# Four seams of a fused network kernel: loops written out, GpSimd given a share, statistics one group later

### What does this kernel compute?

```python
x = x + _layernorm(_L0_attn_ref(_layernorm(x), ...))    # seam n0 adds, and makes the next layernorm
x = x + _layernorm(_L0_ffn_ref(_layernorm(x), ...))     # seam n1
x = x + _layernorm(_L1_attn_ref(_layernorm(x), ...))    # seam n2
x = x + _layernorm(_L1_ffn_ref(_layernorm(x), ...))     # seam n3, then the output is stored

def _layernorm(x, axis=-1, eps=1e-05):
    m = jnp.mean(x, axis=axis, keepdims=True)
    v = jnp.var(x, axis=axis, keepdims=True)
    return (x - m) / jnp.sqrt(v + eps)
```

### What does the change do?

The norm of groups 3 and 7 and the addition of groups 2 and 6 go to GpSimd. The other additions stay on VectorE. VectorE takes the statistics of group g-1 after the addition of group g. The single counters `normed` and `added` become one semaphore per group. All loops of the seam are written out with constant indices. The write of Y goes to VectorE (even tiles, 16), ScalarE (8) and GpSimd (8). The stores wait for their own group's semaphore.

```diff
-            normed, added, stat_done, y_made = sem(tag + "_normed"), sem(tag + "_added"), sem(tag + "_stat"), sem(tag + "_y")
-            stored = sem(tag + "_stored")
+            normed = [sem(f"{tag}_normed_{g}") for g in range(NT // GROUP)]
+            added = [sem(f"{tag}_added_{g}") for g in range(NT // GROUP)]
+            stat_done, y_made, stored = sem(tag + "_stat"), sem(tag + "_y"), sem(tag + "_stored")
+            NG = NT // GROUP
+            POOL_NORMS = [g for g in range(NG) if g % 4 == 3]
+            POOL_ADDS = [g for g in range(NG) if g % 4 == 2]
+            def add(e, g):
+                e.wait_ge(normed[g], GROUP)
+                e.tensor_tensor(group(X, g), group(X, g), group(Z, g), ALU.add).then_inc(added[g], 1)
...
                 @block.vector
                 def _(e):
                     norm.vector(e)
-                    with e.Fori(0, NT // GROUP) as i:
-                        e.wait_ge(normed, i * GROUP + GROUP)
-                        k = bass.ds(i * GROUP, GROUP)
-                        e.tensor_tensor(X[:, k, :], X[:, k, :], Z[:, k, :], ALU.add).then_inc(added, 1)
-                        if not final:
-                            wait_alone(e, added, i + 1)
-                            for t in range(GROUP):
-                                k = bass.ds(i * GROUP + t, 1)
-                                e.bn_stats(flat(STAT[:, k, :]), flat(X[:, k, :])).then_inc(stat_done, 1)
+                    for g in range(NG + 1):
+                        if g < NG and g not in POOL_ADDS:
+                            add(e, g)
+                        if g and not final:
+                            e.wait_ge(added[g - 1], 1)
+                            for k in range((g - 1) * GROUP, g * GROUP):
+                                e.bn_stats(STAT[:, k, :], one(X, k)).then_inc(stat_done, 1)
...
                     if into_y:
-                        with e.Fori(0, NT // GROUP) as i:
-                            for t in range(1, GROUP):
-                                k = bass.ds(i * GROUP + t, 1)
-                                e.tensor_scalar(flat(Y[:, k, :]), flat(X[:, k, :]), RSTD[:, k], NMR[:, k], ALU.mult, ALU.add).then_inc(y_made, 1)
+                        for k in range(NT):
+                            if k % 8 in (0, 2, 4, 6):
+                                e.tensor_scalar(one(Y, k), one(X, k), RSTD[:, k:k + 1], NMR[:, k:k + 1], ALU.mult, ALU.add).then_inc(y_made, 1)
...
                     norm.scalar(e)
-                    with e.Fori(0, NT // GROUP) as i:
-                        for t in range(GROUP):
-                            k = bass.ds(i * GROUP + t, 1)
-                            e.activation(flat(Z[:, k, :]), flat(Z[:, k, :]), ACT.Identity, scale=RSTD[:, k], bias=NMR[:, k])\
-                             .then_inc(normed, 1)
+                    for g in range(NG):
+                        if g not in POOL_NORMS:
+                            for k in range(g * GROUP, (g + 1) * GROUP):
+                                e.activation(one(Z, k), one(Z, k), ACT.Identity, scale=RSTD[:, k:k + 1], bias=NMR[:, k:k + 1]).then_inc(normed[g], 1)
...
+                @block.gpsimd
+                def _(e):
+                    e.wait_ge(norm.nmr, 1)
+                    for g in range(NG):
+                        if g in POOL_NORMS:
+                            for k in range(g * GROUP, (g + 1) * GROUP):
+                                e.tensor_scalar(one(Z, k), one(Z, k), RSTD[:, k:k + 1], NMR[:, k:k + 1], ALU.mult, ALU.add).then_inc(normed[g], 1)
+                    for g in POOL_ADDS:
+                        add(e, g)
+                    if into_y:
+                        e.wait_ge(norm.nmr, 2)
+                        for k in range(NT):
+                            if k % 8 in (3, 7):
+                                e.tensor_scalar(one(Y, k), one(X, k), RSTD[:, k:k + 1], NMR[:, k:k + 1], ALU.mult, ALU.add).then_inc(y_made, 1)
```

More of the change, by code:

```diff
@@ L244, in seam, with group, one @@
         def seam(tag, Z, into_y=False, final=False):
-            normed, added, stat_done, y_made = sem(tag + "_normed"), sem(tag + "_added"), sem(tag + "_stat"), sem(tag + "_y")
-            stored = sem(tag + "_stored")
+            normed = [sem(f"{tag}_normed_{g}") for g in range(NT // GROUP)]
+            added = [sem(f"{tag}_added_{g}") for g in range(NT // GROUP)]
+            stat_done, y_made, stored = sem(tag + "_stat"), sem(tag + "_y"), sem(tag + "_stored")
             norm = Norm(tag)
+            NG = NT // GROUP
+            POOL_NORMS = [g for g in range(NG) if g % 4 == 3]
+            POOL_ADDS = [g for g in range(NG) if g % 4 == 2]
+            def group(t, g):
+                return t[:, g * GROUP:(g + 1) * GROUP, :]
+            def one(t, k):
+                return t[:, k, :]
+            def add(e, g):
+                e.wait_ge(normed[g], GROUP)
+                e.tensor_tensor(group(X, g), group(X, g), group(Z, g), ALU.add).then_inc(added[g], 1)
             with nc.Block() as block:
@@ L285, in _ @@
                     if into_y:
[L286 to L289, removed]
+                        for k in range(NT):
+                            if k % 8 in (1, 5):
+                                e.activation(one(Y, k), one(X, k), ACT.Identity, scale=RSTD[:, k:k + 1], bias=NMR[:, k:k + 1]).then_inc(y_made, 1)
+                @block.gpsimd
[9 more added lines that the diff above has]
+                        e.wait_ge(norm.nmr, 2)
+                        for k in range(NT):
+                            if k % 8 in (3, 7):
+                                e.tensor_scalar(one(Y, k), one(X, k), RSTD[:, k:k + 1], NMR[:, k:k + 1], ALU.mult, ALU.add).then_inc(y_made, 1)
                 @block.sync
@@ L293, in _ @@
                     if final:
[L294 to L297, removed]
+                        for c in range(NG):
+                            e.wait_ge(added[c], 1)
+                            e.dma_start(ov[:, c * GROUP:(c + 1) * GROUP, :], group(X, c)).then_inc(stored, 16)
+                        e.wait_ge(stored, 16 * NG)
         Win, Wx = sb("m_win", [P, 2 * DIN]), sb("m_wx", [P, CH, DTR + 2 * NST])
```

### What does the profiler show before the change?

One profiled execution on the slowest core, in us unless ns is written; L12 is line 12 of the kernel. 1 busy time (PEld: TensorE's weight loads), 2 busy tenths in 40 slices (PEclk: granted clock), 3 DMA queues, 4 the chain that ended last, 5 costly groups with the idle time before them and its releaser, 6 DMA issues. The chain is left out here.

```text
span 2113.5 us, 44750 instructions
## 1 busy us (share of the span) xinstructions
PE 1636.0 (77%) x11768; PEld 1217.4 (58%) x11768; DVE 1675.7 (79%) x4420; ACT 1396.8 (66%) x4344; POOL 1149.4 (54%) x1560
## 2 busy tenths in 40 slices
PE   3888888881899999796999998866666666666476
PEld 2666666660566666583666666664455455555365
DVE  4887777775899998545999996656699999999744
ACT  2988788884687777634777876546755555555545
POOL 1665565661577767104776764000189899999500
PEclk9999999995899999997999999988888888889788
DMA  5000000000000000000000000000233444334001
GB/s 157 18 2 2 2 2 2 1 2 0 1 1 0 0 0 1 1 0 0 2 0 0 0 0 2 1 0 4 86 139 142 152 144 153 145 139 159 20 12 40
DMA packets 28876, 80.90 MB, mean 38 GB/s; under 512 B 6868, under 2 KB 19264, under 8 KB 20416
## 3 DMA queue, kind: packets, MB, share of 16 engines
q1 hardware_dynamic: 28736, 79.44, 10.6%
HBM read 76.81 MB, written 2.62 MB: 38 GB/s over the span
## 5 line engine op out<-in xcount | busy, mean ns | idle before, releaser
L1571 PE MATMUL ps<-Y,ident 128*128 128x256 f32 x1024 | 293.0, 445 | 164.8 <-POOL Y L1455 98.9
L1571 PEld LDWEIGHTS ps<-Y,ident 128*128 128x128 f32 x1024 | 222.7, 225 | 231.4 <-POOL Y L1455 111.8
L760 POOL TENSOR_SCALAR w_probs<-w_probs,w_sum 128x192 f32<-128x192 f32 (+1 forms) x512 | 244.5, 496 | 190.8 <-DVE w_sum L894 190.6
L1497 ACT ACTIVATE ps<-m_dt,m_A 128x255 f32 (+1 forms) x512 | 213.3, 462 | 202.0 <-DVE ps L1528 134.3
L442 POOL TENSOR_SCALAR a_probs<-a_probs,a_sum 128x256 f32<-128x256 f32 x512 | 243.3, 495 | 168.2 <-DVE a_sum L544 168.0
L1449 POOL TENSOR_TENSOR Y<-m_bcb,m_du 128x1024 f32<-128x1024 f32 x128 | 301.1, 2369 | 31.2 <-PE ps L1571 30.5
L811 ACT ACTIVATE w_probs<-w_scores,w_min 128x192 f32<-128x192 f32 (+1 forms) x512 | 212.2, 417 | 100.5 <-DVE w_min L888 99.5
L483 ACT ACTIVATE a_probs<-a_scores,a_min 128x256 f32<-128x256 f32 x512 | 253.6, 501 | 19.2 <-DVE a_min L538 19.2
L538 DVE CUSTOM_DVE_ANT_0 a_scores<-ps,a_dist 128x256 f32<-128x256 f32 x512 | 186.5, 420 | 58.2 <-PE ps L622 32.5
L750 POOL TENSOR_TENSOR w_rs<-w_qk,w_xpos 128x256 f32<-128x256 f32 x256 | 207.3, 840 | 33.0 <-DVE w_qk L864 30.6
L1528 DVE TENSOR_TENSOR_SCAN ps<-ps,Y 128x1024 f32<-128x1024 f32 x96 | 219.7, 2289 | 3.1
(11 more groups left out here) (181 smaller groups left out, 3848.8 us busy)
## 6 DMA issues: line engine op xcount, KB each, us to landing
m_bcb<-m_bc_rows SPq DMA_DIRECT2D x64, 1024.0 KB, 4.6
X<-in_x SPq DMA_DIRECT2D x4, 512.0 KB, 6.6
out_x<-X SPq DMA_DIRECT2D x8, 256.0 KB, 2.3
w_qkv<-in_wqkv SPq DMA_DIRECT2D x2, 768.0 KB, 4.5
a_copies_in<-in_copies SPq DMA_DIRECT2D x1, 1024.0 KB, 7.2
g_w<-in_w SPq DMA_DIRECT2D x2, 341.0 KB
a_rope<-in_rope SPq DMA_DIRECT2D x1, 512.0 KB, 3.8
w_wo<-in_wo SPq DMA_DIRECT2D x2, 256.0 KB, 4.9
```

The costliest lines, as they stand in the source:

```text
L760: e.tensor_scalar(pr, pr, SM[:, m, s, j:j + 1], 1.0, ALU.mult, ALU.mult).then_inc(S["n_ready"], 1)
L1497: e.activation(decay(k)[:, n * SEQ + 1:(n + 1) * SEQ], DT[:, ch, bass.ds(i, 1), 1:SEQ].rearrange("p a s -> p (a s)"), ACT.Exp, scale=A[:, ...
L1571: ins = e.matmul(ps[:, ABANK + m, ch * SEQ:(ch + 1) * SEQ], ident[:, :], HB[:, k % NH, n, :], start=(k == 0 and n == 0), stop=(k == NPC - ...
```

### How long did it take before?

| | us |
|---|---|
| median of 3 runs | 2117.73 (2117.47 to 2120.61) |
| profiled execution, its own time | 2115.32 |
| span of the profiled execution | 2113.5 |
| busy: PE / DVE / ACT / POOL | 1636.0 / 1675.7 / 1396.8 / 1149.4 |
| seam n1: first norm to last statistics | 1415.59 to 1436.35 |
| seam n3: first norm to last addition | 2097.05 to 2110.30 |

### What was predicted before the run?

Each seam was taken as bounded by its own chain, with VectorE lagging and ScalarE's norms setting the final end. Savings of 15.6 + 3 + 2.5 = 21 us, less 2 us for straight code, gave 2099 us, range 2092 to 2109.

### Did it help?

The kernel now needs 1.3% less time.

| | before | after |
|---|---|---|
| median | 2117.60 us (2113.43 to 2120.61, 4 runs) | 2090.56 us (2086.14 to 2097.32, 4 runs) |
| ratio | | 0.987, 95% interval 0.9837 to 0.9902 |
| profiled execution, span | 2113.5 us | 2089.0 us |
| DVE / ACT / POOL busy | 1675.7 / 1396.8 / 1149.4 us | 1662.2 / 1383.3 / 1178.0 us |

The kernel is 27.0 us faster, 1.3%. The forecast was 2099 us with a range down to 2092: the direction was right, and the gain was larger than the range allowed.

The account below looks back on a forecast made before the run.

Parts of the forecast that it names:

- the seams stand alone: In the seams nothing else runs; each is bounded by its own chain over 32 tiles.
- VectorE's work per seam: Seams n0 to n2: six additions at 0.69 and eight statistics groups at 1.10, 12.9 us; 5.2 us less per seam.
- the 0.8 us of waiting: Seam stretch: VectorE still waits some 0.8 us for ScalarE's second group, included in the 15.5 us.
- the dropped wait: VectorE in the seams: statistics one group later drop the wait for its own addition; no separate size given.
- GpSimd keeps up: Seams: eight norms end within 4 us, additions near 6 and 10.7 us, ahead of the statistics needing them.
- The Y write in n0: Seam n0: 24 VectorE instructions become 16, about 5 us, beside eight each on the other engines; 3 us less.
- The final seam: Last seam: ScalarE's norms set the end; 24 norms end after 9.3 us, then GpSimd's addition takes 1.3; 2.5 us less.
- The 2 us taken back for first passes through straight code: Whole kernel: 2 us subtracted from the 21 us gain for first passes through long straight code.

### Why was the prediction right in direction and too small?

The four seams are called n0 to n3 in the order in which they run; the stretch of a seam is the time from its first norm to the end of its last statistics.

The main cause of the measured gain is that VectorE's instructions in the seams no longer pass through short loops, in which each group had a wait of the sequencer for VectorE's own addition, addresses made from registers, and the end of a turn. With the loops written out (and with them one semaphore per group and the wait in its plain form), GpSimd idle in the seams and each group's statistics right behind its own addition, the four seams took 75.1 us in sum, against 96.3 before and 69.2 with the whole change: 21.2 of 27.1 us. In that order the later statistics then lost 2.0 us, and GpSimd's share gained 8.0. The kernel's median was then 2096.3 us, against 2090.6 with the whole change and 2117.6 before.

1. **That the seams stand alone and a gain there reaches the end** held: the sum over the four seams fell by 27.1 us, the median by 27.0. The two profiled spans differ by 24.5 us, because the unchanged stages took 2.6 us longer in the profile after; between profiles they vary by 9 us.
2. **The step that failed: VectorE's work per seam was put at 6 x 0.69 + 8 x 1.10 = 12.9 us, and the stretch from first norm to last statistics at 15.5 us.** It is 13.06 us. The 1.10 us for four statistics was read in the loop and taken for work. Written out, the same four are 0.86 us long, and the next addition starts after 0.78, with no gap. VectorE's start, 1.75 us after the first norm, and the 0.8 us of waiting were as forecast; the work between was 10.5 us and not 12.9, although two of the six additions were lengthened to 0.96 us beside GpSimd. The stretch therefore fell by 7.7 us in each of the first two seams and 5.8 in the third (which ran its loop at 2.15 us a group and not 2.37), 21.2 us where 15.6 were forecast. This one term is 5.6 of the 8 us between the forecast gain of 19 and the measured 27. It would be about 1.9 us more, had the third seam not been taken to be as long as n1 (20.76 us), when it was 18.86.
3. **What the loop cost** was split by changing one thing at a time in the kernel before. With two turns of four groups in place of eight turns, the stretch of seam n1 fell from 20.76 to 17.13 us: per end of a turn that went, the gap of 0.3 us was gone, the statistics were about 0.1 us shorter, and the next addition followed them more closely, some 0.5 us in all. With eight turns, but the statistics one group behind, it fell to 16.59 us: the 0.25 us behind each addition went, and the four statistics took 0.86 instead of 1.10 us. Written out, it is 14.04 us, and there ScalarE's 32 norms (12.4 us) set the pace. The two savings, 3.6 and 4.2 us, are together more than the 6.7 us that were left to gain. In n2 the split is another: two turns brought 1.1 us, the later statistics alone 3.9 (18.86 to 15.01 us), and behind these the ends of its eight turns cost nothing that shows. What the trace of the kernel before shows of the two costs, by the sequencer's rows for one turn (name and duration in ns, first start us):

```profile
L254 DVEq FUSED_REGOPS  x2: 63/63/63, 1422.2 to 1424.6; - x2
...
L254 DVEq COMPARE_BRANCH  x1: 56/56/56, 1424.3 to 1424.3; - x1
...
L141 DVEq EVENT_SEMAPHORE  x1: 21/21/21, 1423.2 to 1423.2; - x1
...
L262 DVEq FUSED_REGOPS  x4: 65/93/99, 1423.3 to 1424.0; - x4
```

   The addition ended at 1423.14. Only then did the sequencer pass its own wait (line 141, the increment right behind the wait, at 1423.2), make the first address (1423.3) and hand over the first statistics, which started at 1423.39. At the end of the turn the branch is at 1424.3, the next register instruction only at 1424.6, the next addition at 1424.83. The Trainium skill, Perfetto Trace Analysis, section "DVE / Act Engine Instruction (TENSOR_ADD, Activation, etc)", says that an engine instruction waits for its semaphores in a queue of its own, while the sequencer goes on to decode the next. The runs fit this: in straight code, where nothing but that wait stands between an addition and its statistics, they start 0.04 us after it; with the wait as an instruction of the sequencer and register instructions behind it, 0.25 us after it. No run kept that form of wait in straight code, so how the 0.25 us divide between the wait and the addresses behind it is open.
4. **Registers as such are not the main cost.** With loops of two turns, all of VectorE's and ScalarE's addresses from registers, and GpSimd's share kept, the stretch was 13.81 us, and eight statistics in a row took 1.63 us, as in straight code. That run had few turns and few waits for the engine's own last result. Its four seams took 72.7 us against 69.2 with all loops written out, so what is left of the loops costs up to 3.5 us.
5. **The statistics one group behind the additions**, which the forecast credited with the dropped wait, are worth time in the loop (4.2 us of n1's stretch) and nothing in straight code: added to the written-out loops alone, they made the stretch 0.65 us longer, 14.69 against 14.04, because eight statistics and not four follow the last addition. GpSimd's share, added to that kernel, gained 8.0 us over the four seams.
6. **GpSimd keeps up** held: its norms took 4.43 us, and 4.95 in n3 (forecast within 4, so a little longer than that), its additions 1.26 us (1.3), and they ended 6.06 and 10.67 us after the first norm (near 6 and 10.7). The whole change against the written-out loops alone is worth 75.1 - 69.2 = 6.0 us: 3.0 in n0, where the Y write fell from 6.24 to 4.24 us, 1.0 and 0.5 in n1 and n2, 1.5 in n3.
7. **The Y write in n0** was forecast at 3 us less and gave about 4 (8.3 us to 4.24); 16 instructions take 0.265 us each and not 0.31. Another 0.3 us at the start of each run of norms had not been counted: ScalarE's first norm followed the bias's start by 0.23 us and not 0.52. In the run whose loops have two turns and register addresses it was 0.52 again.
8. **The final seam** was forecast at 2.5 us less and gave 1.6. Up to the last addition the forecast held: ScalarE's norms shrank from 12.41 to 9.34 us, and from the first norm to the end of the last addition passed 10.67 us against 13.25. What it left out is the end behind it. Two stores waited for GpSimd's last addition, and the span ended 4.45 us after it, against 3.20 before. With the last two stores swapped it was 3.64, and 3.51 with the loops written out alone.
9. **The 2 us taken back for first passes through straight code** were not seen: 24 norms ran in 9.34 us without a gap, 0.385 us apart as in the loop, and VectorE's stretch has none from its third addition on.

Not settled: the third seam lost 0.7 us between its last bias and the next stage (1.54 us before, 2.25 after, 1.79 with the loops written out alone). The traces show where it went. At the end of the stage GpSimd's sequencer clears three ranges of semaphores where it cleared two before, and between the semaphore rows that end the seam and those that end the stage lie 0.8 us before (2016.7 to 2017.5), 1.1 with the loops written out alone (1995.2 to 1996.3) and 1.5 after (1993.1 to 1994.6). That the greater number of semaphores is the cause was not tried by itself. Nor was it tried why the same loop ran at 2.15 us a group in n2 and 2.37 in n0 and n1.

### What carries over to other kernels?

A duration read inside a short loop contains the loop: before summing it as work, look whether the same operation stands anywhere in the profile back to back without a turn or a wait ahead of it, and price it from there. Here the trace of the kernel before had such a row, in the stage ahead of n1: four statistics of the same shape in 0.86 us.

```profile
1411.12 0.86 DVE L1136 BATCH_NORM_STATS2 STAT<-Y 128x6 f32<-128x128 f32 x4
```

In a short loop on the engine that sets the end, a wait for its own last result and the end of the turn can each cost time in every turn. Here the wait cost 0.6 us a group with the slower start of what follows, and the end of a turn 0.5 us in one seam and 0.3 in another. In that other seam it was hidden altogether once the wait was gone. They are worth removing before any work is moved to another engine. Once they are gone, ask again whether a reordering made to hide them still pays; here it did not by itself.

### What did the runs show of the hardware?

- Four statistics of 128 x 128 took 0.86 us in straight code and 1.10 us in the loop of n1; the same loop took 0.98 to 1.00 us for them in n0 and n2, and so did n1 with two turns in place of eight.
- VectorE's addition over 512 columns, 0.69 us alone (maximum 0.694 in the run without GpSimd's share), took 0.96 us beside GpSimd's norms (at 1409.64) and beside GpSimd's addition (at 1412.08); VectorE's first addition in n1 (at 1408.18) kept its 0.69 us beside GpSimd's norms, and there it was the GpSimd norm that took 0.985 us instead of 0.446; in n3 one took 1.411. The statistics, which read one tensor, kept 0.86 us beside it. The Trainium skill, SBUF — State Buffer, section "Who interferes with whom", says that a VectorE instruction with two inputs in SBUF contends with a GpSimd instruction that reads SBUF, and one with a single input outside the two-port modes does not; these rows agree.

```profile
L306 POOL TENSOR_SCALAR Z<-Z,RSTD,NMR x24: 442/448/1411, 481.6 to 2077.5; 128x128 f32<-128x128 f32 x24
L306 POOL TENSOR_SCALAR Y<-Y,RSTD,NMR x8: 443/446/985, 1406.5 to 1410.0; 128x128 f32<-128x128 f32 x8
...
L262 DVE TENSOR_TENSOR X<-X,Y x6: 668/681/964, 1408.2 to 1417.3; 128x512 f32<-128x512 f32 x6
```

(the kernel after by source line: shortest/median/longest ns, first and last start)

- The label of an idle gap can name an engine that was not its cause: 0.31 to 0.35 us before several additions of n1 were put down to ScalarE's norm in the looped kernels, and it was the turn of VectorE's own loop: with four groups in a turn the gap was gone inside the turn.
